# Two post-norm transformer blocks on eight cores: layer 1 scores as bf16 pieces in the array mode that came before, and the MLP of three slots behind the last exponential

## What was changed

- Layer 1 scores: keys and queries become three bf16 pieces each; six products of pieces stand below each other in the rows (2 heads x 8 x 6 = 96), with 4 rows that hide and 3 for the maximum's pieces (100 and 103 rows). A max step is still up to 512 columns; an exp step is two products of 256 columns. If the array's last use was in 32-column tiles, each is issued as four tile products of 32 output rows, else as one whole product (`scores`, `in_tiles_at`).
- The pieces are made by p1, r1, p2, p3 (ACT, POOL, ACT, POOL) in place of hi, lo, heads_hi, heads (ACT, DVE, POOL, POOL), written to DRAM (KW, six DMAs a slot) and read back to the rows (QS, three DMAs a slot instead of 24).
- The MLP of slots 0 to 2: its H products go to the ring of ps_s after the last max step and DVE adds the bias into SBUF; the gelu table is loaded once, after the last exponential; gelu runs on SBUF, and the O products follow. The slot 3 MLP uses the same table load.
- The last unit's values of the last group go to a bank of ps_s, so that ps_acc is copied out for three units earlier, and the last unit by itself (take_end, FE).
- WARM_UP goes from 8 to 18; KEEP_WARM has other places (40 products instead of 41). BONUS, EARLY and the scheduler's handoffs are new, and so is the order of all engines.

```diff
-M_ROWS = (SPLIT_ROWS, SPLIT_ROWS + PAIRS)
-E_ROWS = (M_ROWS[0] + 2, M_ROWS[1] + 2)
+PIECES = 3
+K_PIECES, Q_PIECES = (0, 0, 0, 1, 2, 1), (2, 1, 0, 0, 0, 1)
+TERMS = len(K_PIECES)
+UNIT_ROWS = HEADS_A_UNIT * HD1 * TERMS
+M_ROWS = (SPLIT_ROWS, UNIT_ROWS + PAIRS)
+E_ROWS = (M_ROWS[0] + 2, M_ROWS[1] + PIECES)
...
-WARM_UP = 8
+WARM_UP = 18
...
+LATE = [("H", k) for k in range(4)] + [("O", s) for s in MLP_SLOTS]
...
+def in_tiles_at(order):
+    out = []
+    for step in order:
+        either = step[0] in ("exp", "max") and (E_STEPS if step[0] == "exp" else M_STEPS)[step[1]][0] >= NG0
+        out.append(out[-1] if either else in_tiles(step))
+    return out
...
+            def scores(n, out, weights, moving):
+                if not tiled[n]:
+                    return pe.matmul(out, weights, moving, start=True, stop=True)
+                for t in range(P // BLOCK):
+                    of = slice(BLOCK * t, BLOCK * t + BLOCK)
+                    last = pe.matmul(out[of, :], weights[:, of], moving, start=True, stop=True, tile_position=(0, BLOCK * t))
+                return last
...
-                    pe.matmul(ps_s[m % S_RING][:, 0:wide], q, k, start=True, stop=True).then_inc(s_full, 1)
+                    scores(n, ps_s[m % S_RING][:, 0:wide], q, k).then_inc(s_full, 1)
...
-                        k, q = KF[:, u, keys], QZ(slice(0, E_ROWS[1]), c)[:, u].rearrange("p j n -> p (j n)")
+                        for h in range(2):
+                            v = HEADS_A_UNIT * u + h
+                            q = QZ[:, c, v].rearrange("p j n -> p (j n)")
+                            last = scores(n, out[:, PAIR * h:PAIR * h + PAIR], KF[:, i // 2, v, P * (i % 2):P * (i % 2) + P], q)
+                        last.then_inc(st_full, 1)
+                        continue
...
+                elif kind == "late":
+                    what, k = LATE[a[0]]
+                    out = ps_s[(NM + a[0] % LATE_RING) % S_RING]
...
                 elif a[0] == "gelu":
-                    act.wait_ge(const_done, 1)
                     load_table(GELU_SET)
-                    act.activation(table[:, :], minus_half[:, 0:1], ACT.Gelu)
-                elif a[0] == "exp_back":
-                    load_table(LOG_EXP_SET)
-                    act.activation(table[:, :], minus_half[:, 0:1], ACT.Exp)
+                elif a[0] == "act":
+                    k, first, last = a[1], MLP_SLOTS[0], MLP_SLOTS[-1]
+                    h = hT[:, k, first:last + 1, :].rearrange("p s n -> p (s n)")
+                    act.wait_ge(s_free, NM + k + 1)
+                    act.activation(h, h, ACT.Gelu).then_inc(gelu_done, 1)
```

More of the change, by code:

```diff
@@ L15 @@
+import functools
 from contextlib import ExitStack
@@ L45 @@
 HU = H1 // UNITS1
+VUNITS = H1 // 2
 FK = FF // P
@@ L179 @@
 }
+@functools.cache
 def stages(step):
@@ L238, in needs_of @@
             return out + [r("K", (g, c // 2)), moved("Q", (g, j)) if c >= DIRECT else r("QD", (g, c, j // 2))]
-        return out + [moved("QS", (c, u))]
+        return out + [moved("QS", c)]
+    if kind == "late":
+        what, k = LATE[a[0]]
+        out = [(("late", a[0] - LATE_RING), 0)] if a[0] >= LATE_RING else []
+        return out + ([r("XT3", MLP_SLOTS[-1]), p("ternary", (0, 3)), (("max", NM - 1), 0)] if what == "H" else [p("act", FK - 1), p("ternary", (1, 3))])
+    if kind == "take_end":
+        return [(("values", VALUES_OF[LAST_E[-1]]), 0), (("take", len(GROUPS) - 1), 0)]
     if kind == "take":
         G = a[0]
-        return [(("values", VALUES_OF[LAST_E[G]]), 0)] + ([r("F", G - 2) if G - 2 >= NG0 else p("scale", G - 2)] if G >= 2 else [])
+        last = LAST_E[G] if G < len(GROUPS) - 1 else LAST_E[G] - 2 * PAIRS
+        return [(("values", VALUES_OF[last]), 0)] + ([r("F", G - 2) if G - 2 >= NG0 else p("scale", G - 2)] if G >= 2 else [])
     name, arg = a
[L244 to L247, removed]
+    if name == "H":
+        return [r("XT3", mlp_slots(arg[0])[-1]), p("ternary", (0, 3)), p("gelu")]
+    if name == "act":
+        return [p("gelu"), (("late", arg), 0)]
     if kind == "move":
@@ L250, in needs_of @@
             return [r("Q", arg[0])]
-        return [p("norm4", arg) if name == "out" else p("heads", arg[0]) if name == "QS" else r(name, arg)]
+        return [p("norm4", arg) if name == "out" else p("p3", arg) if name == "KW" else moved("KW", arg) if name == "QS" else r(name, arg)]
     if name == "split":
         return [(("max", batch_steps(arg)[-1]), 0)] + ([r("X", arg - 1)] if arg else [])
-    if name == "H":
-        return [p("gelu", arg[0])]
     if name == "gelu":
-        last = mlp_slots(arg)[-1]
-        return [r("XT3", last), p("ternary", (0, 3))] if arg == MLP_SLOTS[0] else [(("take", len(GROUPS) - 1), 0)]
+        return [(("freed", NE - 1), 0)]
     return {
@@ L288, in engine_orders @@
     chains += [[(kind, name, s) for kind, name in TAIL1] for s in range(PAIRS)]
-    for first in sorted({mlp_first(s) for s in range(PAIRS)}):
-        back = [("part", "exp_back", first)] if first == MLP_SLOTS[0] else []
-        chains += [[("part", "gelu", first)] + [("round", "H", (first, k)) for k in range(FK)] + back + [x for s in mlp_slots(first) for x in (("round", "O", s), ("part", "norm4", s))]]
+    chains += [[("late", n) for n in range(len(LATE))], [("part", "gelu", 0)] + [("part", "act", k) for k in range(FK)]]
+    chains += [[("part", "norm4", s)] for s in MLP_SLOTS] + [[("take_end", 0), ("round", "FE", 0)]]
+    chains += [[("round", "H", (PAIRS - 1, k)) for k in range(FK)] + [("round", "O", PAIRS - 1), ("part", "norm4", PAIRS - 1)]]
     chains += [[("exp", e) for e in range(NE)], [("values", v) for v in range(NV)], [("max", m) for m in range(NM)]]
@@ L303, in engine_orders @@
             for n, gap in needs(step):
-                users.setdefault(n, []).append((step, sum(ns for _, ns in stages(n)) + gap + HANDOFF))
+                users.setdefault(n, []).append((step, sum(ns for _, ns in stages(n)) + gap + handoff(n)))
     weight = {}
@@ L319, in engine_orders, with switch @@
     heads, banks, held = [0] * len(chains), [], {}
-    gelu_table = False
+    tiled = [False]
     line = {}
     def queue_of(step, n):
-        if n and step[0] == "round" and stages(step)[n][0] == "pool":
+        if n and step[0] in ("round", "late") and stages(step)[n][0] == "pool":
             return "statistics", n
         return step[0] if step[0] != "round" else step[1], n
+    def switch(step, n):
+        if n or stages(step)[0][0] != "pe" or in_tiles(step) == tiled[0]:
+            return 0
+        return SCHED["to_tiles"] if in_tiles(step) else SCHED["to_whole"]
     def urgency(step, n):
-        if step[0] in ("exp", "values", "max"):
+        if step[0] in ("late", "take_end"):
+            name, of = step
+        elif step[0] in ("exp", "values", "max"):
             name = step[0]
@@ L335, in urgency @@
             name, of = step[1:] if len(step) > 2 else step
-        return weight[step] + BONUS.get(name, 0) + EARLY.get(f"{name} {of}", 0) + (HOLDS if step[0] == "round" and n else 0)
+        stays = SCHED["stay"] if n == 0 and stages(step)[0][0] == "pe" and in_tiles(step) == tiled[0] else 0
+        one = EARLY.get(f"{name} {of} {step[1]}", 0) if step[0] in ("exp", "values", "max") else 0
+        return weight[step] + BONUS.get(name, 0) + EARLY.get(f"{name} {of}", 0) + one + (HOLDS if step[0] == "round" and n else 0) + stays
     def first_stage(k):
@@ L344, in first_stage @@
             return None
-        start = max([LANDS.get(step[1], 0)] + [done[n] + gap + (0 if gap else HANDOFF) for n, gap in needs(step)])
+        start = max([LANDS.get(step[1], 0)] + [done[n] + gap + (0 if gap else handoff(n)) for n, gap in needs(step)])
         if step[0] == "round" and len(banks) >= PT_RING:
@@ L366, in engine_orders @@
         _, step, n, k = max((x for x in able if stages(x[1])[x[2]][0] == engine and x[0] <= now), key=lambda x: urgency(x[1], x[2]))
[L367 to L370, removed]
         parts = stages(step)
-        end = clock[engine] = now + parts[n][1]
+        end = clock[engine] = now + parts[n][1] + switch(step, n)
+        if engine == "pe" and n == 0:
+            tiled[0] = in_tiles(step)
         order[engine].append(step)
@@ L384, in engine_orders @@
         if n + 1 < len(parts):
-            waiting.append((step, n + 1, end + HANDOFF))
+            waiting.append((step, n + 1, end + SCHED[engine]))
             line.setdefault(queue_of(step, n + 1), []).append(step)
@@ L409 @@
 NORM_OF = {"norm1": "Y", "norm2": "FF", "norm3": "Z", "norm4": "O"}
-STATS = {x[1:]: n for n, x in enumerate(x for x in ORDER["dve"] if x[0] == "round" and x[1] in NORM_OF.values())}
+STATS = {LATE[x[1]] if x[0] == "late" else x[1:]: n for n, x in enumerate(
+    x for x in ORDER["dve"] if (x[0] == "round" and x[1] in NORM_OF.values()) or (x[0] == "late" and LATE[x[1]][0] == "O"))}
```

(80 more changed lines are left out.)

288 lines of the change are left out of this document (186 added, 102 removed), and 45 rows, old and new, of tables (BONUS, EARLY).

## What the kernel has to compute

```python
x = ln(x + attn0(x))   # 8 heads of 128, 2 key/value heads through a latent of 32, causal, softmax
x = ln(x + ffn0(x))    # 128x128 product of int8-rounded rows and columns
x = ln(x + attn1(x))   # 16 heads of 8, rotary positions, causal, softmax over 1024 keys
x = ln(x + ffn1(x))    # ternary weights, 128 -> 512, exact gelu, 512 -> 128
```

## Where the time went without the edit

| | |
|---|---|
| time, median of 3 runs | 235.68 us (235.07 to 236.21) |
| profiled execution, slowest core (core 1) | span 233.1 us |
| all cores | 230.1 to 233.1 us, granted clock 0.983 to 0.991 |
| PE, busy share of the span | 216.6 us, 93% |
| DVE | 168.0 us, 72% |
| ACT | 130.8 us, 56% |
| POOL | 83.0 us, 36% |
| chain that ended last | PE 75%, DVE 8%, issue 6%, SP's queue 4%, ACT 3% |
| layer 1 products of the chain | ps_st 16%, ps_s 17% (both with layer 0's), ps_acc L758 9% |

### Its profile

How to read it: one execution, slowest core, us unless ns; L and a number is a source line. 1 busy time by engine, 2 the same in 40 slices (tenths; PEclk the granted TensorE clock), 3 DMA queues, 4 the chain that set the end, 5 groups by cost and what they waited for, 6 DMA issues and landing times.

```text
span 233.1 us, 5716 instructions; the slowest of 8 cores (230.1 to 233.1 us)
## 1 busy us (share of the span) xinstructions
PE 216.6 (93%) x1993; PEld 132.5 (57%) x1993; DVE 168.0 (72%) x555; ACT 130.8 (56%) x262; POOL 83.0 (36%) x138
## 2 busy tenths in 40 slices
PE   7987899799989999989999999999999999999782
PEld 3465466456547754675575556577556665555541
DVE  0389997667889999999989739998539987110531
ACT  2324547164564674455657545766476777688721
POOL 7200202966944644235224425423631111130331
PEclk9999999799999999999999999999999999999998
DMA  6950049230000002220232032100032200000000
GB/s 158 249 85 7 0 127 285 64 86 4 4 0 0 15 4 68 58 70 17 60 82 68 24 80 61 45 4 3 8 81 66 55 4 2 4 3 0 14 23 11
DMA packets 9931, 11.64 MB, mean 50 GB/s; under 512 B 2466, under 2 KB 7458, under 8 KB 9762
## 3 DMA queue, kind: packets, MB, share of 16 engines
q1 hardware_dynamic: 9808, 11.06, 18.5%
q0 software_dynamic: 96, 0.23, 0.5%
HBM read 4.59 MB, written 0.26 MB: 21 GB/s over the span
## 4 chain that ended last, share of the span: by engine, by line
PE 75%; DVE 8%; issue 6%; SPq 4%; ACT 3%; DMA 1%; POOL 0%; POOLq 0%; DVEq 0%; ACTq 0%
PE ps_s L802 17%; PE ps_st L818 16%; PE ps_acc L765 13%; PE ps_acc L758 9%; SPq L609 4%; PE ps_pt L782 2%; DVE scratch L1264 2%; PE ps_pt L715 2%; PE ps_pt L700 2%; PE ps_st L772 2%; PE ps_pt L719 1%; PE ps_pt L741 1%; PE ps_pt L746 1%; PE ps_pt L657 1%; PE ps_pt L653 1%
## 5 line engine op out<-in xcount | busy, mean ns | idle before, releaser
L857 ACT ACTIVATE probs<-ps_st 128x512 f32<-128x512 f32 x152 | 85.2, 596 | 47.6 <-PE ps_st L818 46.9
L1264 DVE CUSTOM_DVE_ANT_0 scratch<-ps_s,causal 128x256 bf16<-128x256 f32 (+3 forms) x128 | 63.6, 518 | 7.5 <-PE ps_s L802 6.0
L1267 DVE TENSOR_REDUCE mx<-ps_s 128x1 f32<-128x512 f32 x64 | 44.0, 687 | 12.3 <-PE ps_s L802 11.7
L979 POOL TENSOR_SCALAR_AFFINE_SELECT probs<-probs 128x512 f32<-128x512 f32 (+1 forms) x40 | 21.9, 549 | 86.6 <-ACT probs L857 86.1
L802 PE MATMUL ps_s<-KT,queries 96*128 96x512 f32 (+2 forms) x96 | 32.9, 415 | 3.5 <-DVE mx L1264 2.4
L818 PE MATMUL ps_st<-queries,KF 102*128 102x512 f32 x80 | 33.7, 447 | 1.6 <-ACT probs L857 1.5
L802 PE MATMUL ps_s<-KF,queries 100*128 100x512 f32 (+1 forms) x96 | 33.9, 399 | 0.1
L818 PE MATMUL ps_st<-queries,KT 98*128 98x512 f32 x72 | 26.5, 416 | 1.8 <-DMA queries<-mrow 1.8
L758 PE MATMUL ps_acc<-probs,V 128*9 128x128 f32 x640 | 24.8, 274 | 0.4 <-issue 0.3
L802 PEld LDWEIGHTS ps_s<-KT,queries 96*128 96x128 f32 x96 | 16.6, 193 | 13.9 <-DVE mx L1264 5.4
L765 PE MATMUL ps_acc<-probs,V 128*32 128x256 f32 (+1 forms) x320 | 22.7, 376 | 0.0
(11 more groups left out here) (144 smaller groups left out, 287.9 us busy)
## 6 DMA issues: line engine op xcount, KB each, us to landing
queries<-QHLm SPq DMA_DIRECT2D x48, 64.0 KB, 2.0
queries<-QHL SPq DMA_DIRECT2D x24, 64.0 KB, 3.1
KF<-QHL SPq DMA_DIRECT2D x48, 32.0 KB, 1.9
rope<-rope_in SPq DMA_DIRECT2D x1, 1024.0 KB, 8.4
packB<-packB_in SPq DMA_DIRECT2D x1, 965.0 KB, 8.8
xT<-xT_in SPq DMA_DIRECT2D x2, 256.0 KB, 5.1
xr<-xr_in SPq DMA_DIRECT2D x1, 512.0 KB, 13.5
packB<-packB_in SPq DMA_DIRECT2D x1, 512.0 KB, 6.1
```

The lines of the kernel that those rows point to most:

```text
L857: act.activation(probs[:, e % PROBS_RING, :], ps_st[e % ST_RING][:, :], ACT.Exp, scale=SCALE[GROUPS[E_STEPS[e][0]][0]]).then_inc(st_free, 1)
L979: return pool.affine_select(out=view, in_=view, compare_op=ALU.is_ge, fill=0.0, base=0, pattern=[[0, heads], [1, P]], channel_multiplier=-1)
L1264: dve.tensor_tensor_reduce(out=scratch[:, m % 2, 0:w], in0=src, in1=(causal0, causal1)[l][:, 512 - w:512], scale=1.0, scalar=LOWEST, op0=A ...
L1267: dve.reduce_max(dst, src, axis=AX.X).then_inc(s_free, 1)
```

## Timing with the edit

Faster: a run takes 2.6% less time than it did.

| | before | after |
|---|---|---|
| time, median of 4 runs | 235.38 us (234.99 to 236.21) | 229.84 us (227.67 to 230.57) |
| ratio, 95% interval | | 0.9741 (0.9688 to 0.9795): faster |
| slowest core of the profiled execution | core 1, 233.1 us | core 5, 228.6 us |
| cores of the profiled execution | 230.1 to 233.1 us | 221.6 to 228.6 us |

The cores of the kernel before ended within 3 us of each other; those after lie 7 us apart. The page of the kernel after: engines, and the line of the granted clock in 40 slices.

What follows compares the result with a forecast made beforehand. The prediction took TensorE to bound the kernel where layer 1 runs, and summed 235.7 - 7 (array mode) - 2 (gelu batch) + 1.5 (warm-up) = 228.2 us. It gave 228.0 us as likeliest, range 222.5 to 234.0 us.

Steps and rivals of the forecast that it cites:

- TensorE bounds layer 1; 20 to 25 pairs of mode changes at 0.3 us are 7 us less.: Layer 1 scores on TensorE: keeping the array's mode removes 20 to 25 pairs of changes at 0.3 us, 7 us less.
- The gelu batch behind the last exponential gives 3 us and 1 more in the tail; with the work that remains, net 2.: First gelu batch: some 3 us return before the last exponential, about 1 us in the tail; net 2 us less.
- Ten more warm-up products cost 4.5 us, partly repaid by the clock; 1.5 us.: Kernel start: ten more warm-up products cost 4.5 us, partly repaid by higher-clock projections; 1.5 us more.
- tile products may not overlap, 17 us more: Layer 1's 176 score steps: without overlap, tiles cost 0.1 us more each, 17 us, giving about 240 us; slower 0.08.
- The longer way through DRAM: Pieces' longer way through DRAM may cap the gain; no size given.
- VectorE may cap the gain: VectorE, near its limit in the mix of both layers, may cap the gain; no size given.

## Review

### Why the time came out near the forecast, by other steps

The kernel took 229.8 us where 228.0 us (222.5 to 234.0) were forecast. That it came so near is luck: the 7 us that were booked for the array's mode hardly came, and a new order of the engines, for which nothing was booked, gave more than that. The main cause of the measured gain is this order, fitted to the new structure. With the old scheduler weights, handoffs and places of the zero products, and 8 warm-up products, the kernel after takes 237.7 us; with the new ones and the same 8 products it takes 226.2 us. Under the old weights the change of structure is thus a loss of 2.4 us (237.7 against 235.4), the order gives 11.5 us, and the ten extra warm-up products take 3.6 us of it back (229.8).

What the order does is seen in two places. Up to the end of layer 0, cores with 8 warm-up products whose clock hadn't fallen needed 131.7 to 134.5 us in the old order with the old structure, 131.8 us with the new structure under the old weights, and 126.7 to 128.4 us in the new order: about 5 us at the same clock. Between slots 1 and 2 of layer 1 it puts the maximum rows ahead of the six DRAM writes in SyncE's queue and fills TensorE's wait: that slot takes 21.5 us with 8 warm-up products, and 31.6 us with the old weights, where TensorE is busy 5.2 us of 11 and its granted clock in that stretch is 0.72. By an estimate from the granted clock over that slot (0.83 of 31 us) at most about 5 of these 10 us are the low clock, and the rest is waiting. Part of both gains is work moved between the stages: the other stages take 6 us more. The new order wasn't tried with the old structure, whose steps it doesn't fit, and no new weights were sought for the old structure; what these alone could give it stays open, and so does how much of the 11.5 us the places of the zero products give.

- Step: "TensorE bounds layer 1; 20 to 25 pairs of mode changes at 0.3 us are 7 us less." This is the step that failed. The count was near: by the order the array changes modes 142 times before and 90 after, 26 pairs, of which 22 come from the scores that take over the mode before them (134 changes with all scores whole). A score product and a batch of values in turn took 0.99 us before and take 0.67 us in tiles, 0.32 us less; but only 0.21 us of that is the change there and back, and 0.11 us comes with bf16 operands on the whole array (0.88 us). The Trainium skill, "TensorEngine Tiling (Array Packing)", section "Key Properties", says that changing the tiling mode drains the engine; the trace agrees as far as the change costs time, those 0.21 us an alternation. The main fault is what the saved time was worth: with all scores whole in the same order, 134 changes instead of 90, the kernel takes 229.6 us, the same. Over layer 1 on cores at full clock and without a late DMA, TensorE is busy 75.0 of 78.1 us whole and 73.1 of 77.4 us in tiles, and layer 0 differs by about 0.5 us: about 1 us of the 7 reaches the span, and the rest was spent waiting. VectorE was busy 56 us and ScalarE 53 us in the same stretch, so neither was full either; of the 3.1 us that TensorE waits with all scores whole, 3.0 end with one of these two, so they set the pace at times. TensorE's 93% busy had been read as "what I take from it shortens the span". In a less fitted order the array mode counts more: under the old weights 237.7 us in tiles and 240.7 us whole.
- Step: "The gelu batch behind the last exponential gives 3 us and 1 more in the tail; with the work that remains, net 2." The size holds: that part alone, in the kernel before, gives 1.8 us. The parts were not as said: 5.7 us won in slot 3 and 4.3 us lost at the end, where a gain was forecast. The kernel after loses nothing at the end (14.4 against 14.9 us), since its H products run among the exponentials and the last group's chain goes first.
- Step: "Ten more warm-up products cost 4.5 us, partly repaid by the clock; 1.5 us." The sign holds, the size doesn't: 3.6 us in the kernel after, 0.3 to 0.6 us in the kernel before. Behind ten more products the first projection starts 1.4 to 3.3 us later, and the first eight take 0.97 us instead of up to 1.85; the first group ends 1.6 us later. About 2 us of the 3.6 are seen at full clock. The rest falls together with more falls of the clock in the profiled execution and with a DMA that landed late on five cores, which the ten products aren't shown to cause.
- The forecast put no term on "a new order" at all. It was the largest one.
- The guard "tile products may not overlap, 17 us more" doesn't hold: eight tile products of an exp step and the batch of values behind them follow each other every 0.67 us. "The longer way through DRAM" was named as a cap without a price. Under the old weights it shows in slot 2, which is 10 us longer than in the new order with the same 8 warm-up products. "VectorE may cap the gain" had no price either, and was nearer to what happened than the sum.

### What to carry to other kernels

- Before time saved on a busy engine is booked, ask what the next engine's floor is in that stretch and whether the order lets the work behind move up. Taking the saving away again in an otherwise unchanged kernel is the cheapest test. Here it changed the time by nothing that the runs can tell, and by about 1 us on cores at full clock.
- When a change comes with a new static order, run the new structure under the old order, or as near to it as it goes. Structure and order can have opposite signs, here +2.4 us for the structure under weights that weren't made for it, and -11.5 us for the order.
- Look at single cores, and compare those whose clock didn't fall. Where the cores of one program spread from 221.6 to 228.6 us, a DMA that lands 2 us later and the lower clock behind the wait for it make much of the difference, and the slowest core is the metric. And test the warm-up again after each change of order: 18 products instead of 8 cost 0.3 to 0.6 us in one order and 3.6 us in the other, about 2 us of these at full clock.

### What the runs showed of the hardware

- What a change between the whole array and 32-column tiles costs depended on the operands: with float32r scores the alternation with a batch of values took 0.99 us, with bf16 scores on the whole array 0.88 us, and with bf16 scores in tiles, no change, 0.67 us. Where scores follow scores, both kinds go at about the same rate (0.23 and 0.22 us for 512 columns).
- Four tile products of a 103-row, 256-column bf16 score do run side by side: two such sets (eight products) take 0.23 us from their start to that of the values behind them (200.51 to 200.74); whole 512-column products in a row take as much each (2.32 us for ten).
- The same step in the same program can see the clock fall on one core and not on another: waits of 2.63 to 3.57 us were followed by products at half rate, those of 1.16 to 1.43 us weren't. This is no rule for other kernels: in the kernel before, the longest wait of TensorE near 40 us was 0.94 to 1.58 us, and the clock fell soon after on all eight cores. A core whose clock fell once, for a few us, in layer 0 of the kernel after was some 3 us behind one whose clock didn't (103.0 to 103.4 against 100.0 to 100.2 us for the stretch); about 1.5 of these are the longer wait itself.
- The same DMA of the same program can land late on some cores: the 1 MB load near 31 us took 9.2 us on one core and 5.7 us on another, and one of three rows of maxima took 3.3 to 3.8 us on five cores and 1.7 us on three.
- Small DMAs that one engine issues wait for each other in the order of issue, about half a microsecond each here. Rows that lay ready in SBUF at 162.4 us stood behind three writes still to be issued (162.50, 162.99 and 163.54) and their own three issues; the product that waited for them began at 167.08.
